# The causal mask of an attention layer: a VectorE addition in PSUM in place of a TensorE product

## The edit

The product with the mask is removed from each score tile, and with it the two bfloat16 matrices. GpSimd makes a 32-bit mask instead, and VectorE adds it in place to the diagonal block in PSUM once the three score products are done. VectorE waits for that addition by a semaphore before it takes the maximum of the tile.

```diff
--- before.py
+++ after.py
@@ -1294,11 +1294,11 @@
         probs = [S.sb(f"probs{i}", [P, (i + 1) * P]) for i in range(NZ)]
         pT = {x: S.sb(f"pT_{x}", [P, NZ, SEQ], R) for x in "hl"}
         nmax, rsum, rinv = S.sb("nmax", [P, NQT]), S.sb("rsum", [P, NQT]), S.sb("rinv", [P, NQT])
-        identb, maskb = S.sb("identb", [P, P], BF), S.sb("maskb", [P, P], BF)
+        mask = S.sb("mask", [P, P])
         raw_full, pj_ready, pj_read, s_ready, s_read, t_ready, t_read, mo_ready, mo_read = (
             S.sems("a_" + s, 2) for s in ("raw_full", "pj_ready", "pj_read", "s_ready", "s_read", "t_ready", "t_read", "mo_ready", "mo_read"))
-        (hi_ready, w_ready, pj_hi, max_ready, inv_ready, scaled, t_hi, mix_hi, made) = (S.sem("a_" + s) for s in (
-             "w_hi", "w_ready", "pj_hi", "max_ready", "inv_ready", "scaled", "t_hi", "mix_hi", "made"))
+        (hi_ready, w_ready, pj_hi, masked, max_ready, inv_ready, scaled, t_hi, mix_hi, made) = (S.sem("a_" + s) for s in (
+             "w_hi", "w_ready", "pj_hi", "masked", "max_ready", "inv_ready", "scaled", "t_hi", "mix_hi", "made"))
         def groups(eng, stages):
 
             for what, i in AORDER:
@@ -1392,12 +1392,9 @@
         @block.gpsimd
         def _(pool):
 
-            pool.memset(identb[:, :], 0.0).then_inc(made, 1)
-            pool.memset(maskb[:, :], 0.0).then_inc(made, 1)
-            pool.wait_ge(made, 2)
-            pool.affine_select(out=identb[:, :], in_=identb[:, :], compare_op=ALU.not_equal, fill=1.0,
-                               base=0, pattern=[[-1, P]], channel_multiplier=1).then_inc(made, 1)
-            pool.affine_select(out=maskb[:, :], in_=maskb[:, :], compare_op=ALU.is_ge, fill=-1e30,
+            pool.memset(mask[:, :], 0.0).then_inc(made, 1)
+            pool.wait_ge(made, 1)
+            pool.affine_select(out=mask[:, :], in_=mask[:, :], compare_op=ALU.is_ge, fill=-1e30,
                                base=0, pattern=[[-1, P]], channel_multiplier=1).then_inc(made, 1)
             def stages(g, what, i):
                 if what == "split" and not early(g, i):
@@ -1407,13 +1404,12 @@
 
             pool.wait_ge(hand.b_full, 32)
             pool.tensor_tensor(hand.wcol[:, :], hand.factors[:, 0, :], hand.factors[:, 1, :], ALU.mult).then_inc(made, 1)
-            pool.wait_ge(made, 5)
+            pool.wait_ge(made, 3)
             for c in range(2):
                 pool.tensor_tensor(hand.B[:, c, :], hand.B[:, c, :], hand.wcol[:, c:c + 1].broadcast_to([P, HID]), ALU.mult).then_inc(hand.bw_ready, 1)
 
         @block.tensor
         def _(pe):
-            pe.wait_ge(made, 4)
 
             def project(g, x, i, ks):
 
@@ -1445,7 +1441,6 @@
                     after(pe, s_read[i % 2], g, NQT // 2, i // 2 - 1)
                     qq, kk = q[u % 2], k_[u % 2]
                     pe.matmul(bank[:, 0:width], qq["h"][:, at], kk["h"][:, 0:width], start=True, stop=False)
-                    pe.matmul(bank[:, t * P:width], identb[:, :], maskb[:, :], start=False, stop=False)
                     pe.matmul(bank[:, 0:width], qq["h"][:, at], kk["l"][:, 0:width], start=False, stop=False)
                     pe.matmul(bank[:, 0:width], qq["l"][:, at], kk["h"][:, 0:width], start=False, stop=True).then_inc(s_ready[i % 2], 1)
                 elif what == "pturn":
@@ -1530,6 +1525,8 @@
 
         @block.vector
         def _(dve):
+            dve.wait_ge(made, 2)
+
             def stages(g, what, i):
                 if what == "values":
                     after(dve, pj_hi, g, NPJ, pj_count(what, i))
@@ -1542,6 +1539,9 @@
                 elif what == "scores":
                     width = (i % NZ + 1) * P
                     after(dve, s_ready[i % 2], g, NQT // 2, i // 2)
+                    block = sb_[i % 2][:, width - P:width]
+                    dve.tensor_tensor(block, block, mask[:, :], ALU.add).then_inc(masked, 1)
+                    after(dve, masked, g, NQT, i)
                     dve.tensor_reduce(nmax[:, i:i + 1], sb_[i % 2][:, 0:width], AX.X, ALU.max, negate=True).then_inc(max_ready, 1)
                     if i % NZ > 0:
                         normalise(g, i - 1)
```

## What the kernel has to compute

```python
q = jnp.einsum('bsd,de->bse', hidden_states, wq).reshape(B, S, H, DQ)
kv = jnp.einsum('bsd,de->bse', hidden_states, wkv)
k = kv[..., :H * DN].reshape(B, S, H, DN)
v = kv[..., H * DN:H * (DN + DV)].reshape(B, S, H, DV)
scale = DQ ** (-0.5)
scores = jnp.einsum('bqhd,bkhd->bhqk', q[..., :DN], k) * scale
causal = jnp.tril(jnp.ones((S, S), dtype=bool))
scores = jnp.where(causal[None, None], scores, NEG_INF)
probs = jax.nn.softmax(scores, axis=-1)
attn = jnp.einsum('bhqk,bkhd->bqhd', probs, v).reshape(B, S, H * DV)
return jnp.einsum('bse,ed->bsd', attn, wo)
```

## The kernel as it stood

| | before |
|---|---|
| median of 3 runs | 2976.13 us (2974.08 to 2977.84) |
| the profiled execution | 2968.85 us, span 2967.0 us |
| PE busy | 2809.9 us (95%) |
| PEld busy | 2234.2 us (75%) |
| DVE busy | 1833.7 us (62%) |
| ACT busy | 1764.8 us (59%) |
| POOL busy | 1264.3 us (43%) |
| attention, about 1863 to 2905 us | 256 score tiles in 64 units |

### Profiler output for the unedited kernel

The page is one execution under the profiler, slowest core; times in us unless marked ns, Lnnn a source line. Parts: engine busy times, 40 slices in busy tenths (PEclk is TensorE's granted clock), DMA queues, the critical chain, the costliest instruction groups (busy, mean ns, idle before and its releaser), DMA issues. The chain is left out here.

```text
span 2967.0 us, 51120 instructions
## 1 busy us (share of the span) xinstructions
PE 2809.9 (95%) x16712; PEld 2234.2 (75%) x16712; DVE 1833.7 (62%) x3154; ACT 1764.8 (59%) x3137; POOL 1264.3 (43%) x1226
## 2 busy tenths in 40 slices
PE   3599999999999999999999977999999999999997
PEld 3477777777777777777777766888888888888875
DVE  4267767767667667577677655545555555555555
ACT  1387777777777777777877742434444434434433
POOL 0257666667576666666675653111020201111003
PEclk9799999999999999999999988999999999999999
DMA  2322222222221222222222111101010101001001
GB/s 71 109 74 89 74 86 75 74 75 78 90 69 71 74 89 74 89 72 74 82 86 74 58 47 36 36 29 36 21 50 14 50 14 43 29 28 37 20 15 47
DMA packets 65692, 175.20 MB, mean 59 GB/s; under 512 B 15536, under 2 KB 22064, under 8 KB 65456
## 3 DMA queue, kind: packets, MB, share of 16 engines
q1 hardware_dynamic: 65456, 172.32, 16.9%
HBM read 166.98 MB, written 5.31 MB: 58 GB/s over the span
## 5 line engine op out<-in xcount | busy, mean ns | idle before, releaser
L1510 ACT ACTIVATE probs<-a_s,nmax 128x128 f32<-128x128 f32 (+3 forms) x256 | 135.1, 528 | 383.6 <-DVE nmax L1545 383.4
L799 POOL TENSOR_TENSOR M<-srow,cf 128x512 f32<-128x512 f32 x256 | 280.1, 1114 | 102.5 <-DMA srow<-scratch_s_row 102.5
L707 DVE SCALAR_TENSOR_TENSOR hs<-pj,cw,hs 128x511 f32<-128x511 f32 (+2 forms) x384 | 286.0, 745 | 55.7 <-ACT hs L638 46.7
L791 POOL TENSOR_TENSOR yb<-hst,cf 128x512 f32<-128x512 f32 x128 | 142.1, 1110 | 291.1 <-ACT hst L671 269.8
L73 PE MATMUL pj<-xh,whs_h 128*128 128x512 f32 x512 | 213.4, 417 | 43.9 <-POOL whs_l L784 29.7
L73 PE MATMUL pj<-wg_h,xh 128*128 128x512 f32 x512 | 239.9, 469 | 1.4 <-POOL wg_l L784 1.4
L1380 POOL TENSOR_TENSOR awo_l<-araw,awo_h 128x1024 fp32r<-128x1024 f32 x16 | 39.9, 2491 | 468.5 <-ACT awo_h L1376 468.5
L743 DVE TENSOR_TENSOR M<-M,cbm 128x512 f32<-128x512 f32 x256 | 218.1, 852 | 22.4 <-issue 15.0
L73 PE MATMUL ob<-wo_h,gh 128*128 128x512 f32 x512 | 212.8, 416 | 17.6 <-DVE wo_l L715 8.7
L683 ACT ACTIVATE gh<-gb 128x512 fp32r<-128x512 f32 x128 | 76.3, 596 | 220.9 <-PE gb L602 220.8
L1551 DVE TENSOR_TENSOR pT_l<-a_t,pT_h 128x128 fp32r<-128x128 f32 (+3 forms) x256 | 124.3, 486 | 131.3 <-ACT pT_h L1517 131.3
(11 more groups left out here) (270 smaller groups left out, 8378.6 us busy)
## 6 DMA issues: line engine op xcount, KB each, us to landing
srow<-scratch_s_row SPq DMA_DIRECT2D x128, 512.0 KB, 4.8
raw<-in_scan_pieces SPq DMA_DIRECT2D x96, 512.0 KB, 3.3
araw<-in_attention_pieces SPq DMA_DIRECT2D x64, 512.0 KB, 3.2
raw<-in_bc_pieces SPq DMA_DIRECT2D x16, 256.0 KB, 2.6
scratch_coef<-coef SPq DMA_DIRECT2D x1, 2624.0 KB, 9.0
cf<-scratch_coef SPq DMA_DIRECT2D x16, 164.0 KB, 3.9
x_raw<-in_xT SPq DMA_DIRECT2D x1, 2048.0 KB, 8.1
acc<-in_x SPq DMA_DIRECT2D x1, 2048.0 KB, 14.0
```

The source lines that it names most:

```text
L707: dve.scalar_tensor_tensor(out[:, shift:], bank[:, 0:SEQ - shift], w[:, 3 - shift:4 - shift], out[:, shift:], ALU.mult, ALU.add).then_inc( ...
L791: pool.tensor_tensor(yb[i % 4][:, :, :], hst[i % 2][:, :, :], coef(half, SKIP, 0), ALU.mult).then_inc(skip_ready, 1)
L799: pool.tensor_tensor(M[n % 4][:, :, :], srow[i % 2][:, 4 * a:4 * a + 4, :], cf[half][:, at:at + 4].unsqueeze(2).broadcast_to([P, 4, P]), A ...
L1510: act.activation(probs[i % NZ][:, :], sb_[i % 2][:, 0:width], ACT.Exp, bias=nmax[:, i:i + 1], accum_out=rsum[:, i:i + 1]).then_inc(s_read[ ...
```

## Forecast, written ahead of the run

The prediction took TensorE as the limit in the attention stage, its queue otherwise full. Removed mask products save 27 us and longer mix waits give back 4 us: 2976 - 27 + 4 = 2953 us, range 2943 to 2967 us.

## Measured

New time over old: 0.996, so close to no change.

| | before | changed |
|---|---|---|
| median (8 runs each, same chip) | 2975.15 us (2973.05 to 2977.84) | 2964.91 us (2958.74 to 2966.97) |
| ratio | | 0.996, 95% interval 0.9951 to 0.997 |
| the profiled execution | 2968.85 us, span 2967.0 us | 2966.97 us, span 2965.2 us |
| PE busy | 2809.9 us | 2791.6 us |
| DVE busy | 1833.7 us | 1903.6 us |

The account below looks back on a forecast made before the run.

Parts of the forecast that it names:

- The worth of one product: TensorE, attention score groups: each removed mask product saves 0.12 us, somewhat less for the 128-wide form; 256 save about 27 us.
- The addition: VectorE, 128x128 block in PSUM: 0.28 us plus about 0.04 us gap, so each maximum and exponential comes about 0.32 us later.
- The mix waits: TensorE waiting for the last transposed probabilities, about one mix per head group: two masks add up to 0.64 us; 4 us lost.
- nothing waits elsewhere: Other mixes in attention: they arrive late enough to lose nothing; rival, all 64 have too little slack, about 2990 us; slower 0.06.
- The tail: Last attention units: no separate term; their masks are counted among the 256 saved, about 27 us in all.

## Looking back

### Why the gain was 10 us and not 23

The main cause: taking the mask products from TensorE frees 28 us of its work, but in a quarter of the attention units TensorE is not the limit. There the round trip from a unit's last scores over VectorE and ScalarE back to its transposes is. The addition made that trip 0.32 us longer and the missing products made TensorE reach its end sooner, so it waits there 0.94 us in place of 0.29 us, 16 times: 10.4 us. Longer waits at seven mixes cost 3.4 us more, and the additions in the tail of the attention 2 us.

The forecast was 2953 us, with 2943 to 2967 us as its range, and 2964.91 us lies inside. That it does is partly luck: the forecast gave back 4 us of what it freed, and some 18 us of 28 are lost, most of it in a wait that it took to be absent.

All times in us. A unit is one head of one sequence, with four score tiles, the transposes of 1 to 4 blocks of their probabilities and one mix, the product with the values. Units follow each other in a fixed order that repeats after 8, a head group; the column "8 units" is the distance from mix to mix over one such group in the loop. The short intervals are the two in eight, from one unit's mix to the next, in which TensorE has least to do. The last column is the step from a unit's 3-block to its 4-block transposes, where nothing is waited for and in the short intervals.

| kernel | ratio to before | 8 units | short interval | step, free / held |
|---|---|---|---|---|
| before | 1 | 133.3 | 12.58 | 0.81 / 1.11 |
| changed: no product, addition | 0.996 | 131.7 | 12.81 | 0.69 / 1.63 |
| no product, no addition (no causal mask) | 0.993 | 130.6 | 12.47 | 0.69 / 1.31 |
| product and addition | 1.0039 | 134.2 | 12.92 | 0.81 / 1.44 |
| changed, fourth tile normalised early | 0.9937 | 130.8 | 12.39 | 0.69 / 1.25 |
| before, fourth tile normalised early | 0.9976 | 132.6 | 12.24 | 0.81 / 0.81 |

- **The worth of one product, right.** The forecast took 0.12 us or less each, 27 us in all, from a score group's length beside that of three like products. Intervals without a wait fell from 16.39 to 15.86 us, from 14.99 to 14.58 and from 22.02 to 21.65, on average 0.44 us for four products, 0.11 us each. With neither product nor addition they are 15.86, 14.55 and 21.61 us, so the additions as such slow TensorE by 0.04 us at most where it does not wait. The Trainium skill ("TensorE: Matmul & The Clock Gate", section "Back-to-back issue gap") puts a 128-column product at 134 cycles, 56 ns, alone and at some 81 ns in a sustained stream; this trace has 110 ns for a bfloat16 product between 32-bit ones, and the measurement decides.
- **The addition, right.** Forecast 0.28 us and a gap of 0.04; measured 0.29 us and 0.32 us from start to start of addition and maximum. Put in with the product kept, it lengthened the held step by 0.33 us.
- **The mix waits, right in kind, with the parts mis-sized.** The forecast put two additions ahead of such a wait, up to 0.64 us more at about one mix in each of eight head groups, 4 us in all. Measured are 1.44 to 1.47 us in place of 0.98 at six mixes, 0.47 us more, and 0.55 us at the first mix, which did not wait before: 3.4 us. Only one addition counts there: put in with the product kept, it took these six waits to 1.31 us, 0.33 us more; with the product removed and nothing added they are 1.13 us, 0.15 us more by TensorE's earlier arrival.
- **The step that failed: that nothing waits elsewhere.** The forecast read TensorE's slack from the listed waits of its products, and these showed none in the loop but the mixes. The transposes of the fourth tile were 0.29 us late even then: moving that tile's normalisation ahead in the kernel before, with no work added or removed, brought the step to 0.81 us and saved 8 us. A product shows as idle time only what lies between the end of the record in front and its own start, 0.14 us at the place that was looked at, and that was not listed; its weight load shows 0.34 us. Among TensorE's weight-load waits in the kernel before, from 1870 to 2870 us, is this row (total us, times, longest):

```profile
PEld a_t L1456 <- DVE probs L1566: 4.9, 15, 0.3
```

  Everything the change did at that place was then loss: 0.33 us for the longer trip, and 0.32 us because TensorE came sooner (with neither product nor addition the held step is 0.62 us above the free one, against 0.29 us before). The Trainium skill ("Perfetto Trace Analysis", section "Identifying the Most-Contended Engine") says that the busy share of matmuls is not a good measure of how close TensorE is to its limit, because they are pipelined. The trace agrees that this share is a poor guide: from 2000 to 2260 us of the kernel before TensorE was busy for 258 of 260 us, and it still came to each of these transposes 0.29 us too early.
- **The tail, left out.** The forecast counted the products of the last units as saved. There little other work fills TensorE: the last three distances between mixes are 11.0, 10.3 and 8.5 us before and 12.0, 11.3 and 10.2 us after. The first two of them grew by 1.0 us each also where the addition was put in alone, and did not grow (11.0 and 10.3 us) where the product was removed and nothing put in its place, so these 2 us are the additions in series. The first grew with the clock at 2.4 GHz throughout. The third is another matter: with neither product nor addition it took 10.4 us, so its growth is not shown to be the addition's. The granted clock there was 0.99 before, 0.71 after and, in that third kernel, 0.66 (busy us of each engine; the number ahead of the last two is the clock):

```profile
2879.00:2889.40 10.40, 6.82 (x26) 5.43 (x26) 5.02 (x13) 3.58 (x9) 0.00 (x0) 0.66 0.00 0
```

  What lies behind the last mix took 61.5 us before, 64.4 us after and 64.4 us with neither, at a granted clock of 0.94, 0.87 and 0.87. These are single executions, and two others of the kernel with the product, in other orders, took 62.9 and 63.5 us; what part the change has in this is open.

The sum per eight units: 3.5 us of products removed, less twice 0.65 us and once 0.48 us, leaves 1.7 us; measured 1.6 us, 13 us over eight head groups. Less the 2 us of the additions in the tail it comes to about 11 us; the medians show 10 us. By the runs that take the parts alone, removing the product is worth 20 us (ratio 0.993) and the addition costs 12 us (ratio 1.0039).

Neither of two other orders of work undoes it. With the fourth tile normalised ahead of the two splits on VectorE the changed kernel comes to 0.9937, but the kernel before gains as much. With the transposes placed behind 1.4 us of other products in the two slots, the held step is gone but the mix waits instead, short intervals are 12.76 us, and the changed kernel is at 0.9978 where the kernel before, in the same order, is at 0.9984. In the changed kernel each order ran into the next wait close behind the first; in the kernel before short intervals came to 12.24 and 12.22 us, with no wait listed at either place. The better order without any addition was not tried, nor was an order that shortens the trip itself.

Not explained: in the profiled execution the scan, which the change does not touch, ended 4.3 us later than before. Two orders of the kernel without the product ended it 3.7 us earlier than that, and the kernel with neither product nor addition as late as the changed one (1751.39 us), so it can vary without the addition. Single executions cannot show more.

### What to carry to other kernels

Before moving work from the busiest engine to one with room, look for the places where the busiest engine comes just in time for a result of the other: there the move loses on both sides, as the chain gets longer and the earlier arrival turns into waiting. Read TensorE's waits from the weight loads as well as from the products, and compare the same step in a place with slack and in one without. A wait that is reordered away may only show what lies close behind it, so change the order in both kernels before crediting it to the change.

### What the hardware showed beyond the expectation

A bfloat16 product of 128 columns between 32-bit products has a record of 0.23 us and cost TensorE 0.11 us, by its removal from intervals without waits. In place in PSUM, VectorE adds a 128x128 block in 0.29 us, 0.01 us more than a subtraction of that size from PSUM to SBUF. In the tail, where TensorE was busy 12.60 of 20 us after against 14.81 us before, the granted clock came to 0.79 in place of 1.00, and to 0.70 in place of 0.91 in the next 20 us. The busy time alone does not tell which it will be: with the product kept and the 4-block transposes behind more work, TensorE was busy 14.70 of the first 20 us, and the clock was 0.77.
